# Splitting the work of a compressed interaction network differently among the engines: unrolled steps, gathers by step, pair loads on two queues

### What is the reference?

```python
e = jnp.stack([tbl_0[ids[:, 0]], ..., tbl_38[ids[:, 38]]], axis=1)   # 1024 x 39 x 16
x0 = xk = e
for idx, (W, b) in enumerate(((w0, b0), (w1, b1), (w2, b2))):
    z = jax.nn.relu(jnp.einsum('bhd,bkd,hks->bsd', x0, xk, W) + b[None, :, None])   # s = 128
    if idx != 2:
        xk = z[:, :64, :]
        direct.append(z[:, 64:, :])
    else:
        direct.append(z)
logit = jnp.sum(jnp.concatenate(direct, axis=1), axis=-1)            # 1024 x 256
h = jnp.concatenate([logit, dense_ctx], axis=1)
h = jnp.maximum(h @ W_top1 + b_top1, 0.0)
h = jnp.maximum(h @ W_top2 + b_top2, 0.0)
y = h @ W_top3
```

### Which lines change?

The steps are unrolled in the program instead of running in loops over chunks. The gathers are made by step: 11 indirect transfers, each of 117 rows from one joined table, land in the layout of layer 0, with the columns of a step in the order (row, position) instead of (position, row); there are no transposes of them. Six stores a step write the scratch. The upper half of each pair tile is loaded by ScalarE's queue and the lower by SyncE's, in five equal parts of four tiles instead of three of four tiles and one of eight. The shift loads of the next step stand between the second and third pair part of the current one. GpSimd multiplies layer 0 tile by tile (512 columns each) and has no low parts; VectorE makes all of them, one part behind its products, which are all of four tiles. Each of layers 1 and 2 has 8 split tiles and the tail, where layer 1 had 10 and layer 2 had 12. The weights are put in tile order before the launch. The diff, cut:

```diff
-SPLIT = {1: (2, 3, 5, 6, 7, TAIL), 2: (0, 2, 4, 5, 6, 7, TAIL)}
-TWICE = {1: (0, 2, 4, 6), 2: (2, 4, 6)}
-POOL_LOWS = {1: (3,), 2: (5,)}
-LAST_POOL_LOWS = (0, 2, 5, 7)
...
+NG = TILES // GT
+PARTS = 5
+PT = TILES // PARTS
+PG = PT // GT
+TAIL = NG - 1
+SPLIT = (1, 3, 5, 7, TAIL)
+NS = len(SPLIT)
+PLAIN_TILES = [t for g in range(NG) if g not in SPLIT for t in (2 * g, 2 * g + 1)] + [TILES - 2]
+SPLIT_TILES = [t for g in SPLIT if g != TAIL for t in (2 * g, 2 * g + 1)]
+NP, NSP = len(PLAIN_TILES), len(SPLIT_TILES)
 RING = 8
 HRING = 4
+GPS = -(-SB // SLOTS)
+EB = 4
...
+            def store(i):
+                sp.wait_ge(*emb_ready(i))
+                for j in range(SLOTS):
+                    cols = GPS * D if j < SLOTS - 1 else (SB - GPS * (SLOTS - 1)) * D
+                    at = slice(j * GPS * D, j * GPS * D + cols)
+                    sp.dma_start(x0_dram[i, 0:F, at], emb[j * F:(j + 1) * F, i % EB, 0:cols]).then_inc(s_scr[i % EB], 16)
+                    sp.dma_start(x0_dram[i, F:ROWS_X, at],
+                                 emb[j * F:j * F + ROWS_X - F, i % EB, 0:cols]).then_inc(s_scr[i % EB], 16)
             def load_shifts(i):
...
+                sp.wait_ge(*stored(i))
+                if i > 0:
+                    sp.wait_ge(s_used0, i)
...
-            def load_pairs(i, parity):
-                for part, (t0, t1) in enumerate(zip(PAIRS, PAIRS[1:])):
-                    if not (isinstance(i, int) and i < 2):
-                        sp.wait_ge(s_prod, G_STEP * i + (G_FIRST - 2 * G_STEP + (NG if t1 == TILES else t1 // GT)))
-                    for j in range(2):
-                        tiles = len(range(2 * t0 + j, min(2 * t1, F), 2))
-                        at = row(i, 2 * t0 + j)
-                        sp.dma_start(x0_pair[j * HALF:(j + 1) * HALF, parity, t0:t0 + tiles, :],
-                                     bass.AP(at.tensor, at.offset, [[0, HALF], [2 * N, tiles], [1, N]])
-                                     ).then_inc(s_pair[parity][part], 16)
-            def chunk(c):
-                sp.wait_ge(s_scr, 32 * (c + 1))
-                sp.sem_inc(s_sp_note, 1)
-                for q in range(QS):
-                    i = QS * c + q
-                    if not (isinstance(c, int) and i == 0):
-                        sp.wait_ge(s_used0, i)
-                    load_shifts(i)
-                    load_pairs(i, q % 2)
...
+            def load_pairs(i, part):
+                if i >= 2:
+                    sp.wait_ge(s_prod, first_group(2, i - 2) + PG * (part + 1))
+                sp.dma_start(*pair_half(i, part, 0)).then_inc(s_pair[i % 2][part], 16)
+            store(0)
+            load_shifts(0)
+            sp.wait_ge(s_pad, 1)
+            for part in range(PARTS):
+                load_pairs(0, part)
+            sp.dma_start(eye[:, :], ident).then_inc(s_eye, 16)
+            store(1)
+            load_shifts(1)
+            for part in range(PARTS):
+                load_pairs(1, part)
+            store(2)
+            load_shifts(2)
+            for k in range(2, STEPS):
+                if k + 1 < STEPS:
+                    store(k + 1)
+                load_pairs(k, 0)
+                load_pairs(k, 1)
+                if k + 1 < STEPS:
+                    load_shifts(k + 1)
+                for part in range(2, PARTS):
+                    load_pairs(k, part)
...
-            def gather(f0, f1):
-                for f in range(f0, f1):
-                    pool.indirect_dma_start(emb[:, f * D:(f + 1) * D], None, tables[f][:, :],
-                                            bass.IndirectOffsetOnAxis(ap=ids_now[:, f:f + 1], axis=0)).then_inc(s_emb, 16)
...
-            def products0(step, part):
-                if part == 0:
-                    pool.wait_ge(s_shift, 2 * SLOTS * 16 * (step + 1))
-                a, b = POOL_GROUPS[part]
-                nc.gpsimd.tensor_tensor(x0_shift[:, a:b, :], x0_shift[:, a:b, :],
-                                        x0_rep[:, :].unsqueeze(1).to_broadcast([ROWS0, b - a, N]),
-                                        ALU.mult).then_inc(s_prod0, 1)
-            def low_parts(l, g, c, q):
-                sg, sk = slot_of(c, q, l)
-                k = SPLIT[l].index(g)
-                slot = (sg + g) % RING
-                pool.wait_ge(s_hi, start_of(c, q, l)[1] + k + 1)
-                nc.gpsimd.tensor_tensor(low[:, slot, :, :], prod[:, slot, :, :],
-                                        high[:, (sk + k) % HRING, :, :].bitcast(FP32), ALU.subtract).then_inc(s_lo_pool, 1)
...
-            chunk(CHUNKS - 1)
+            pool.wait_ge(s_ids, 32)
+            nc.gpsimd.tensor_tensor(idx[:, :], idx[:, :], idx_base[:, :].to_broadcast([ROWS0, G_COLS]),
+                                    ALU.add).then_inc(s_idx, 1)
+            pool.wait_ge(s_idx, 1)
+            def gather(i, g0, g1):
+                if i >= EB and g0 == 0:
+                    pool.wait_ge(*stored(i - EB))
+                for g in range(g0, g1):
+                    at = i * GPS + g
+                    pool.indirect_dma_start(emb[:, i % EB, g * D:(g + 1) * D], None, table[:, :],
+                                            bass.IndirectOffsetOnAxis(ap=idx[:, at:at + 1], axis=0)).then_inc(s_emb[i % EB], 16)
+            def products0(i, t0, t1):
+                if t0 == 0:
+                    pool.wait_ge(s_shift, 2 * SLOTS * 16 * (i + 1))
+                for t in range(t0, t1):
+                    n = rows0(t)
+                    nc.gpsimd.tensor_tensor(x0_shift[0:n, t, :], x0_shift[0:n, t, :], x0_rep[0:n, :],
+                                            ALU.mult).then_inc(s_prod0, 1)
+            for i in range(4):
+                gather(i, 0, GPS)
+            for i in range(2, STEPS):
+                products0(i, 0, TILES0)
+                if i + 2 < STEPS:
+                    gather(i + 2, 0, GPS)
...
+            def layer0(i):
+                if i > 0:
+                    pe.wait_ge(s_d[0], i)
+                for t in range(TILES0):
+                    n = rows0(t)
+                    pe.wait_ge(s_prod0, TILES0 * i + t + 1)
+                    last = nc.tensor.matmul(z_ps[0][:, :], w_0[0:n, t, :], x0_shift[0:n, t, :],
+                                            start=(t == 0), stop=(t == TILES0 - 1))
+                last.then_inc(s_used0, 1)
...
+            def load_pairs(i, part):
+                if i >= 2:
+                    act.wait_ge(s_prod, first_group(2, i - 2) + PG * (part + 1))
+                act.dma_start(*pair_half(i, part, 1)).then_inc(s_pair[i % 2][part], 16)
...
+            for k in range(2, SLOTS_ALL):
+                if k < STEPS:
+                    act.wait_ge(*stored(k))
+                for part in range(PARTS):
+                    for g in range(PG * part, PG * (part + 1)):
+                        if g in SPLIT:
+                            round_high(2, k - 2, g)
+                    if k < STEPS:
+                        load_pairs(k, part)
+                        if part == 2:
+                            relu_next(0, k)
+                    if k > STEPS and part == 3:
+                        relu_last(k - 3)
+                if k <= STEPS:
+                    relu_next(1, k - 1)
+                if k < STEPS:
+                    for part in range(PARTS):
+                        for g in range(PG * part, PG * (part + 1)):
+                            if g in SPLIT:
+                                round_high(1, k, g)
+                        if part == 3:
+                            relu_last(k - 2)
...
+            def products(l, i, part):
+                g = first_group(l, i) + PG * part
+                if g + PG > RING:
+                    dve.wait_ge(s_used, g + PG - RING)
+                if part == 0:
+                    dve.wait_ge(s_x[l], i + 1)
+                if l == 1:
+                    dve.wait_ge(s_pair[i % 2][part], 32 * (i // 2 + 1))
+                slot = GT * (g % RING)
+                nc.vector.tensor_tensor(ring[:, slot:slot + PT, :], x0_pair[:, i % 2, PT * part:PT * (part + 1), :],
+                                        x_dup[l][:, :].unsqueeze(1).to_broadcast([S, PT, N]),
+                                        ALU.mult).then_inc(s_prod, PG)
+            def low_parts(l, i, part):
+                for g in range(PG * part, PG * (part + 1)):
+                    if g not in SPLIT:
                         continue
-                    step, parity = step_of(c, q, l), q % 2
-                    g = 0
-                    while g < NG:
-                        groups = 2 if g in TWICE[l] else 1
-                        products(l, g, groups, c, q, step, parity)
-                        for at in due:
-                            low_parts(*at, c, q)
-                        due = [(l, x) for x in range(g, g + groups) if x in lows_of(c, q, l, False)]
-                        g += groups
-                        if l == 2 and g == SUM01_AT:
```

(174 more changed lines are left out.)

454 lines of the change are left out of this document (110 added, 344 removed).

### Where does the old version spend its time?

The page is one execution under the profiler, slowest core; times in us unless marked ns, Lnnn a source line. Parts: engine busy times, 40 slices in busy tenths (PEclk is TensorE's granted clock), DMA queues, the critical chain, the costliest instruction groups (busy, mean ns, idle before and its releaser), DMA issues.

```text
span 1628.0 us, 14710 instructions
## 1 busy us (share of the span) xinstructions
PE 1329.4 (82%) x3960; PEld 754.0 (46%) x3960; DVE 1376.0 (85%) x927; ACT 581.2 (36%) x703; POOL 827.9 (51%) x472
## 2 busy tenths in 40 slices
PE   0067797888898898888888898889988897898889
PEld 0033454545455454445544454445544454454446
DVE  3055798999889898899888999889899999989994
ACT  0012433333343343334333343234433433343345
POOL 6616556565556555565466555554566533223340
PEclk9998899999999999899998999899989999999999
DMA  4398857777877776776877778677867767777610
GB/s 93 55 194 167 169 125 157 159 153 149 178 148 166 149 166 132 160 146 133 188 153 154 152 164 159 138 150 155 178 139 148 152 152 154 157 155 154 143 34 1
DMA packets 136664, 235.23 MB, mean 144 GB/s; under 512 B 18018, under 2 KB 25299, under 8 KB 136644
## 3 DMA queue, kind: packets, MB, share of 16 engines
q1 hardware_dynamic: 123364, 227.30, 68.2%
q0 software_dynamic: 11776, 7.69, 2.6%
q10 hardware_dynamic: 1504, 0.01, 0.1%
HBM read 229.83 MB, written 5.12 MB: 144 GB/s over the span
## 4 chain that ended last, share of the span: by engine, by line
POOL 39%; issue 35%; DMA 11%; PE 8%; DVE 3%; SPq 2%; ACT 2%; POOLq 0%; DVEq 0%; ACTq 0%
POOL emb L342 19%; POOL x_shift L358 11%; DMA x_rep<-x_scratch 9%; POOL low L368 8%; PE z_ps L454 4%; PE z_ps L466 2%; DVE prod L766 1%; DVE low L785 1%; ACT high L602 1%; DMA x_pair<-x_scratch 1%; SPq L286 1%; SPq L288 1%; SPq L298 1%; PE z_ps L528 0%; PE z_ps L529 0%
## 5 line engine op out<-in xcount | busy, mean ns | idle before, releaser
L766 DVE TENSOR_TENSOR prod<-x_pair,x_dup 128x2048 f32<-128x2048 f32 (+1 forms) x416 | 733.5, 1788 | 119.3 <-DMA x_pair<-x_scratch 74.6
L602 ACT CAST high<-prod 128x1024 fp32r<-128x1024 f32 x352 | 360.7, 1045 | 763.2 <-DVE prod L766 741.9
L785 DVE TENSOR_TENSOR low<-prod,high 128x1024 fp32r<-128x1024 f32 x282 | 499.0, 1782 | 31.5 <-ACT high L602 30.9
L466 PE MATMUL z_ps<-prod,w 128*128 128x512 f32 x1024 | 482.9, 598 | 7.8 <-DVE prod L766 7.8
L358 POOL TENSOR_TENSOR x_shift<-x_shift,x_rep 117x2048 f32<-117x2048 f32 (+1 forms) x62 | 261.9, 4236 | 357.2 <-DMA x_rep<-x_scratch 356.9
L342 POOL DMA_INDIRECT emb<-tbl,ids_now x312 | 361.5, 1159 | 91.4 <-issue 82.3
L466 PE MATMUL z_ps<-high,w_hi 128*128 128x512 f32 x768 | 378.0, 492 | 12.6 <-DVE high L782 10.5
L454 PE MATMUL z_ps<-x_shift,w 117*128 117x512 f32 (+1 forms) x448 | 260.2, 740 | 130.4 <-POOL x_shift L358 103.1
L368 POOL TENSOR_TENSOR low<-prod,high 128x1024 fp32r<-128x1024 f32 x70 | 190.0, 2716 | 303.0 <-ACT high L602 302.7
L466 PE MATMUL z_ps<-high,w_lo 128*128 128x512 f32 (+1 forms) x768 | 313.5, 408 | 0.0
L466 PE MATMUL z_ps<-low,w_hi 128*128 128x512 f32 x704 | 232.6, 412 | 82.2 <-DVE low L785 43.1
(11 more groups left out here) (57 smaller groups left out, 272.8 us busy)
## 6 DMA issues: line engine op xcount, KB each, us to landing
x_pair<-x_scratch SPq DMA_DIRECT2D x192, 512.0 KB, 6.7
x_shift<-x_scratch SPq DMA_DIRECT2D x64, 546.0 KB
x_pair<-x_scratch SPq DMA_DIRECT2D x32, 1024.0 KB, 7.8
x_pair<-x_scratch SPq DMA_DIRECT2D x32, 896.0 KB, 11.6
x_shift<-x_scratch SPq DMA_DIRECT2D x32, 468.0 KB
x_rep<-x_scratch SPq DMA_DIRECT2D x96, 78.0 KB
emb<-tbl,ids_now POOLq DMA_INDIRECT x312
x_scratch<-x0t POOLq DMA_DIRECT2D x16, 312.0 KB, 7.7
```

Of the source, the lines that this page charges most:

```text
L466: last = nc.tensor.matmul(z_ps[l][:, :], w, p, start=first[0], stop=(left == 0))
L602: nc.scalar.copy(high[0:n, (sk + k) % HRING, 0:b - a, :], prod[0:n, (sg + g) % RING, 0:b - a, :]).then_inc(s_hi, 1)
L766: nc.vector.tensor_tensor(ring[:, slot * GT:slot * GT + b - a, :], x0_pair[:, parity, a:b, :], x_dup[l][:, :].unsqueeze(1).to_broadcast([S ...
L785: nc.vector.tensor_tensor(low[0:n, slot, 0:b - a, :], prod[0:n, slot, 0:b - a, :], high[0:n, (sk + k) % HRING, 0:b - a, :].bitcast(FP32), ...
```

### How fast was the old version?

| | before |
|---|---|
| measured time, median of 3 | 1627.45 us |
| the profiled execution's span | 1628.0 us |
| VectorE busy | 1376.0 us (85%) |
| TensorE busy | 1329.4 us (82%) |
| GpSimd busy | 827.9 us (51%) |
| ScalarE busy | 581.2 us (36%) |
| DMA engines: share of the hardware queue, mean rate | 68.2%, 144 GB/s |
| 200 to 800 us: VectorE, TensorE busy; DMA share, rate | 548.43, 524.06 us; 0.75, 154 GB/s |
| 200 to 800 us: granted TensorE clock | 0.95 of full |
| 200 to 1400 us: pair products on VectorE, 2048 columns | 180 of 2281 ns |
| 200 to 1400 us: pair products on VectorE, 1024 columns | 156 of 1212 ns |
| split matmuls back to back, from one start to the next | 0.23 us |
| TensorE's longest sums of waits | 103.1 us for the layer 0 products of GpSimd, 58.4 us for the first gather, 43.1 us for VectorE's low parts, 38.9 us for GpSimd's low parts |
| VectorE's longest sums of waits | 74.6 us for the pair loads, 55.3 us for the first shift load |

### Faster or slower?

New time over old: 1.0309, so slower.

The changed kernel takes 1683.09 us (median of 4 runs, 1671.4 to 1684.47) against 1629.66 us for the kernel before (4 runs): ratio 1.0309, 95% interval 1.025 to 1.0367. It is slower by 3%.

What follows compares the result with a forecast made beforehand. VectorE and TensorE were taken to bind nearly together, at 42.8 us a step instead of 46.2. 1627 - 102 (30 steps) - 40 (start) gives 1485, with 10 us for new waits 1495 us, range 1440 to 1590.

Steps and rivals of the forecast that it cites:

- the early shift loads: In each step, loading layer 0 tiles earlier takes away most of TensorE's 3.1 us wait for GpSimd's layer 0 products.
- some coupling in the step: Per step, engines hold each other up somewhat, with the DMA engines at about 0.81 instead of 0.75; 42.8 us expected.
- 10 us for new waits in all: Over the whole kernel, an allowance of 10 us for new waits, added to 1485 us.
- The rival: Per step, ScalarE's issues block 2 us each or pair loads miss 20 us: 47 to 48 us, about 1650 us; slower 0.07.
- VectorE's work: Per step, products 22.8, low parts 9.8, tails and sums 3.5, collisions 3.8: 39.9 us instead of 43.2.
- Collisions with GpSimd: In VectorE's low parts, standing still while GpSimd multiplies: about 3.8 us a step should stay of 6.2.
- TensorE's work: Per step, six tiles turned plain add 1.1 us and the dropped transposes save 0.6: 40.8 us.
- The six tiles from split to plain: On TensorE, three matmuls 0.23 us apart become two records of 0.44 us: plus 1.1 us a step.
- The start: Before the first products, 11 gathers instead of 39 to wait for: they begin about 40 us earlier.

### Why was the prediction wrong?

**What decided the time.** The changed kernel issues the shift loads (the layer 0 tiles) of the next step between the second and third of the five pair parts (the loads of the tiles that VectorE multiplies in layers 1 and 2) of the current one, and the pair loads behind them come too late for VectorE. With the shift loads moved behind all five parts, and nothing else changed, the kernel took 1358.0 us instead of 1683.09; with them put among the pair loads of the kernel before, that kernel took 1827.72 us instead of 1628.57. In the changed kernel VectorE waits 415.5 us for pair loads (74.6 us before), 14.4 us in a step of 50.0, and the third part takes 24 to 25 us from its issue to its landing.

**Why the place matters so much.** Each of the five pair parts comes free only when layer 2, two steps earlier, has made its product from it, and layer 1 needs it filled again five products later. With the shift loads last, the first part came free at 696.8 us and was needed at 715.7, the fifth at 714.7 and 728.7: 14 to 19 us for each part of 1 MB, and 32 us for the 5.1 MB of all five. The shift loads (1.84 MB, about 9 us at the 179 to 221 GB/s of the full windows) are needed only at the next layer 0. Put ahead of the third part, they move the traffic of the whole step into one stretch of about 37 us in which the DMA engines are busy, and leave them nearly empty for some 12 us, in which the pair buffer is not free yet and the shift loads have already landed. VectorE stops, TensorE runs dry, and its granted clock drops to half. With the shift loads last they fill the empty stretch: DMA share 0.93 instead of 0.76, clock 1.00 instead of 0.89, step 38.6 us instead of 50.0. Ahead of the fifth part only, the kernel took 1529.9 us. With just the semaphore wait of the shift loads left in the middle (SyncE waits until TensorE has used the layer 0 tiles), it took 1364.78 us, so the wait alone does not do it; the bytes have to stand there.

**The step of the prediction that failed.** It read the early shift loads as a gain only: they "take most of the 3.1 us wait away", TensorE's wait for GpSimd's layer 0 products. They did, since that wait is gone. But what they delay was put at nothing: the pair parts behind them had no term of their own in the sum, only some coupling in the step and 10 us for new waits in all. The prediction costed the DMA engines by the mean share of a step (0.81 instead of 0.75) and so took them to have room. A mean below 1 says nothing about a stretch in which a load has a deadline. In place of that nothing the runs showed 14.4 us of pair wait a step, and 325 us for the place of the shift loads. The forecast of 42.8 us a step became 50.0, and 1495 us became 1683.

**The rival.** Its way to the other side was ScalarE's issues of half the pair loads, at 2 us each, or the 5 MB of pair loads not arriving in 20 us between layer 2 and layer 1, with 47 to 48 us a step and 1650 us. The second names what was then seen, pair loads that come too late, but not the reason: with the shift loads last the same 5.1 MB came without a wait, so it is not their size but what stands ahead of them. That 1650 us is near 1683 is in part luck. The way was given 7%. Windows of 4 us of the kernel before show stretches with a DMA share of 1.0 and more beside some at 0.00 (764 to 772 us), which its mean of 0.75 hides. ScalarE's issues took 0.58 to 0.61 us each, not 2 us. Still, having the pair loads on two queues is a second, smaller cause: with all of them on SyncE's queue and the shift loads in the middle the kernel took 1628.37 us, 3% less. The runs don't separate how the two queues share the DMA engines from the cost of ScalarE's issues; the first may be the likelier, since with the shift loads last two queues were 1.4% faster than one (1358.0 against 1377.08 us). The Trainium skill ("DMA: Bandwidth & Descriptors", Issuing engines are not separate DMA queues) says that transfers issued by different engines run on the same 16 DMA engines and interleave, and that several issuers save only issue time. The traces agree with the first: in the full windows the DMA share is the same with two queues (1.01 to 1.08) and with one (1.03 to 1.07). For the second this case has measured effects both ways, 3% slower and 1.4% faster, which a saving of issue time alone doesn't cover.

**VectorE's work, sized too high.** Forecast 39.9 us a step; measured 34.6 (693.0 us busy per 1000, of 50.0), and 35.1 with the shift loads last. Collisions with GpSimd (VectorE's low parts standing still beside GpSimd's products) were put at 3.8 us; with the shift loads last the low parts' mean came to 1.38 us, 8 x (1.38 - 1.22) = 1.3 us. The starting values were high too: the 6.2 us of collisions before are 5.0 by the rows (233 low parts of VectorE in 26 steps, 9.0 x (1.775 - 1.22)), and the 43.2 us of work are 42.2 (548.43 of 600 us, of 46.2). The two sums over the embedding positions, which the new column order makes contiguous, took 0.68 us each instead of 1.05. The Trainium skill ("SBUF — State Buffer", SBUF: two separate sides) says that a GpSimd operation that reads SBUF and a VectorE operation with two SBUF inputs exclude each other for the whole instruction. This case agrees on both sides: a low part, with two such inputs, took 5.19 us beside a 4.5 us GpSimd product and 1.22 us alone, and the products, whose second input is in PSUM, took 2281 to 2284 ns in the mean in the kernel before and in every variant.

**TensorE's work.** Forecast 40.8 us a step, which carried the old clock of 0.95; 38.1 us were measured at a clock of 1.00 with the shift loads last, and 40.2 at 0.89 in the changed kernel. That is about the same work, as 0.95 x 40.8 = 38.8. The six tiles from split to plain are not where time was lost.

**The start.** Forecast 40 us earlier. The first layer 0 product came 35.5 us earlier, and layer 1 of step 1 45 us earlier. That part was right. The step's 3.8 us over 30 steps would be 114 us; from layer 1 of step 1 to the last pair product the changed kernel took 95.5 us longer, since the 14.4 us of pair wait came 29 times only and not in the first and last steps, and the end 3.4 us longer. Less the 45 us of the start that gives the 54 us between the two spans.

### What carries over to other kernels?

When one queue carries loads with different deadlines, put those first whose buffer comes free late and whose user comes soon, and those whose user comes later behind them; an early issue of an unhurried load is paid by the hurried ones behind it. Judge the DMA engines in windows shorter than a step: a mean share of 0.76 hid 37 busy and some 12 nearly empty us. When a change has many parts, run it with one moved load put back: here the rest of the change was worth 17% (1358.0 us), which the order of the loads had hidden.

### What did the runs show of the hardware that was not expected?

- **An idle stretch costs clock besides.** TensorE had no matmuls from 748.7 to 758.9 us. Its granted clock fell to 0.50 (1.2 GHz) within that stretch, at about 751 us, and was still there until 764 us, 5 us after the work had started again. 40.2 us of TensorE's busy time a step stood against 38.1 at full clock, 2.2 of the 11.4 us a step lost. With the shift loads last, where TensorE was busy 98.6% of the time, the clock was 1.00 from 200 to 1200 us.
- **A second queue for the same loads changed sign with the order.** It cost 3% with another load in the middle of one queue and gave 1.4% without; why was not isolated.
- **A 5.4 us hold of the queue cost little or nothing.** The third pair part, issued that much later on one queue, still came in time (1364.78 us against 1358.0; the intervals of the ratios overlap), while about 9 us of transfers in the same place, with the hold, cost 11.4 us a step.
